# Attention and the first weight tiles interleaved, later tiles joined and weighed whole, five weight slots

## The edit

Tile 0 is loaded, decoded and weighed in three pieces of 1024 columns (gate, up, down), and its steps stand between those of attention in the orders of ScalarE and VectorE; tile 1 is decoded whole and joined and weighed in two parts; from tile 2 on join and weighing take the whole tile. TensorE's order of attention changes, y has five slots, and gate and up of a tile from 2 on wait for the whole tile.

```diff
-    CODE_SLOTS, SCALE_SLOTS, Y_SLOTS, Z_SLOTS = 3, 2, 4, 3
+    CODE_SLOTS, SCALE_SLOTS, Y_SLOTS, Z_SLOTS = 3, 2, 5, 3
+    def piece(k, p):
+        return (p * GU, (p + 1) * GU) if k == 0 else (0, cols(k))
+    def made(k, p=2):
+        return p + 1 if k == 0 else k + 3
+    def last_piece(k, p):
+        return (p * GU, (p + 1) * GU) if k == 0 else ((0, 2 * GU), (2 * GU, COLS))[p] if k == 1 else (0, cols(k))
+    def finished(k, p=2):
+        return p + 1 if k == 0 else 4 + min(p, 1) if k == 1 else k + 4
...
+            load_codes0(0)
+            load_codes0(1)
+            load_scales0(0)
+            load_scales0(1)
+            load_codes0(2)
+            load_codes(1)
+            load_scales0(2)
             load_scales(1)
+            load_codes(2)
...
             exp_k(0)
+            copy_ctxT(0)
+            copy_expkT(0)
             exp_q(0)
-            copy_ctxT(0)
+            copy_ctxT(1)
             exp_k(1)
+            make_z0(0, 0)
+            make_z0(0, 1)
+            make_y0(0, 0)
+            make_y0(0, 1)
             exp_q(1)
-            copy_ctxT(1)
-            copy_expkT(0)
             copy_expkT(1)
-            make_z0(0)
-            make_y0(0)
-            make_y1(0)
+            make_y1(0, 0)
+            make_z0(0, 2)
+            make_z3(0, 0)
+            make_y1(0, 1)
+            make_y0(0, 2)
+            make_z3(0, 1)
+            make_z0(1)
+            make_y0(1)
+            make_y1(0, 2)
+            make_y1(1)
             normalise(0)
-            make_z3(0)
+            make_z3(0, 2)
             normalise(1)
+            make_z0(2)
+            make_y0(2)
             copy_xT(0)
             copy_xT(1)
-            make_z0(1)
-            make_y0(1)
-            for k in range(1, TILES):
+            make_z3(1)
+            for k in range(2, TILES):
...
-            def join_y(k, part):
-                a, b = (0, cols(k) - N) if part == 0 else (cols(k) - N, cols(k))
+            def join_y(k, p=0):
+                a, b = last_piece(k, p)
...
             max_k(0)
+            rsum_k(0)
             dve.wait_ge(x_in[0], 16)
             stats(0, 0, xs[0])
+            shift(0, 0)
             max_k(1)
-            shift(0, 0)
             dve.wait_ge(x_in[1], 16)
             stats(0, 1, xs[1])
+            rden_q(0)
+            clip_z(0, 0)
+            rsum_k(1)
+            mask_kv(0)
             shift(0, 1)
-            rsum_k(0)
-            rden_q(0)
-            rsum_k(1)
+            clip_z(0, 1)
+            bend_z(0, 0)
+            soft_q(0)
+            bend_z(0, 1)
             rden_q(1)
-            soft_q(0)
-            mask_kv(0)
+            add_attn(0)
+            mask_kv(1)
+            join_y(0, 0)
             soft_q(1)
-            mask_kv(1)
-            clip_z(0)
-            bend_z(0)
-            add_attn(0)
+            join_y(0, 1)
+            clip_z(0, 2)
             shift(1, 0)
             add_attn(1)
+            bend_z(0, 2)
+            clip_z(1)
             shift(1, 1)
-            for part in range(2):
-                join_y(0, part)
-                weigh(0, part)
-            clip_z(1)
             bend_z(1)
-            for k in range(1, TILES):
+            weigh(0, 0)
+            weigh(0, 1)
+            join_y(0, 2)
+            weigh(0, 2)
+            clip_z(2)
+            bend_z(2)
+            join_y(1, 0)
+            weigh(1, 0)
+            join_y(1, 1)
+            weigh(1, 1)
+            for k in range(2, TILES):
                 gated(k - 2)
                 clip_z(k + 1)
                 bend_z(k + 1)
-                for part in range(2):
-                    join_y(k, part)
-                    weigh(k, part)
+                join_y(k)
+                weigh(k)
...
             turn_ctx(0)
+            turn_expk(0)
             turn_ctx(1)
-            turn_expk(0)
             denominators(0)
+            k_times_v(0)
             turn_expk(1)
+            turn_rden(0)
             denominators(1)
-            k_times_v(0)
-            turn_rden(0)
+            attend(0)
             k_times_v(1)
             turn_rden(1)
-            attend(0)
             attend(1)
...
             def gate_up(k):
-                pe.wait_ge(w_ready, k + 1)
...
+                    pe.wait_ge(w_ready, finished(k, g) if k == 0 else finished(k, 0))
```

More of the change, by code:

```diff
@@ L55, in xattn_ffn, with loads @@
     assert C == P and N == 2 * WIDE and B == 2 and COLS == 2 * GU + N and HALF_COLS == GU + N and 2 * T == WIDE
-    CODE_SLOTS, SCALE_SLOTS, Y_SLOTS, Z_SLOTS = 3, 2, 4, 3
+    CODE_SLOTS, SCALE_SLOTS, Y_SLOTS, Z_SLOTS = 3, 2, 5, 3
     def cols(k):
         return COLS if k < FULL else HALF_COLS
+    def piece(k, p):
[6 more added lines that the diff above has]
+        return p + 1 if k == 0 else 4 + min(p, 1) if k == 1 else k + 4
+    def loads(k, slots):
+        return k // slots + (1 if k % slots else 0)
     with ExitStack() as st:
@@ L95, in xattn_ffn @@
         inter = [sb(f"inter{s}", [P, T]) for s in range(2)]
-        ctxT = [ys[2][:, b * N:(b + 1) * N] for b in range(B)]
-        expk = [ys[3][:, b * N:(b + 1) * N] for b in range(B)]
-        rdenw = [a[:, B * N:(B + 1) * N] for a in (ys[2], ys[3])]
+        ctxT = [ys[3][:, b * N:(b + 1) * N] for b in range(B)]
+        expk = [ys[4][:, b * N:(b + 1) * N] for b in range(B)]
+        rdenw = [a[:, B * N:(B + 1) * N] for a in (ys[3], ys[4])]
         expkT = cs
@@ L108, in xattn_ffn @@
         pCtxT, pExpkT = [pair[0], pair[1]], [pair[2], pair[0]]
-        pRdenT, pAttn, pX2T = [pair[1], pair[2]], [pair[0], pair[1]], [pair[2], pair[3]]
+        pRdenT, pAttn, pX2T = [pair[2], pair[1]], [pair[0], pair[1]], [pair[2], pair[3]]
         pDen = [pairs[3][:, b, 0:HT * HEADS] for b in range(B)]
-        pKV = [pairs[3][:, b, 0:P] for b in range(B)]
+        pKV = [pairs[3][:, b, P:2 * P] for b in range(B)]
         pOut = [[pairs[m][:, h, :] for h in range(2)] for m in range(B)]
@@ L130, in xattn_ffn @@
         x2_ready, x2_turned, xT_ready = sem("x2_ready"), sem("x2_turned"), sem("xT_ready")
+        code0_in, scale0_in = [sem(f"code0_in{p}") for p in range(3)], [sem(f"scale0_in{p}") for p in range(3)]
         code_in = [sem(f"code_in{s}") for s in range(CODE_SLOTS)]
@@ L137, in xattn_ffn @@
         y0_ready, y1_ready, y_joined, w_ready = sem("y0_ready"), sem("y1_ready"), sem("y_joined"), sem("w_ready")
-        y_joined1, w_ready1 = sem("y_joined1"), sem("w_ready1")
         gate_done, up_done, silu_ready = sem("gate_done"), sem("up_done"), sem("silu_ready")
@@ L158, in load_scales, with load_codes0, load_scales0 @@
                                  src[h:h + 1, :].to_broadcast([BLOCK, cols(k)])).then_inc(scale_in[k % SCALE_SLOTS], 16)
+            def load_codes0(p):
+                a, b = piece(0, p)
+                sp.dma_start(code[0][:, a:b], codes[0][:, a:b]).then_inc(code0_in[p], 16)
+            def load_scales0(p):
+                a, b = piece(0, p)
+                for h in range(2):
+                    sp.dma_start(scale[0][h * BLOCK:(h + 1) * BLOCK, a:b],
+                                 scales[0][h:h + 1, a:b].to_broadcast([BLOCK, GU])).then_inc(scale0_in[p], 16)
             for b in range(B):
@@ L162, in _ @@
                 sp.dma_start(xs[b][:, :], x[b]).then_inc(x_in[b], 16)
[L163 to L166, removed]
+            load_codes0(0)
[5 more added lines that the diff above has]
+            load_scales0(2)
             load_scales(1)
+            load_codes(2)
             for k in range(SCALE_SLOTS, TILES):
                 if k + 1 < TILES:
-                    sp.wait_ge(z2_ready, k + 2 - CODE_SLOTS)
+                    sp.wait_ge(z2_ready, made(k + 1 - CODE_SLOTS))
                     load_codes(k + 1)
-                sp.wait_ge(w_ready1, k - SCALE_SLOTS + 1)
+                sp.wait_ge(w_ready, finished(k - SCALE_SLOTS))
                 load_scales(k)
@@ L250, in prelu, with make_z0, make_y0 @@
                 return nc.scalar.activation(dst, src, ACT.Prelu, bias=b, scale=a, alpha=slope)
-            def make_z0(k):
+            def make_z0(k, p=0):
                 if k >= TILES:
                     return
-                act.wait_ge(code_in[k % CODE_SLOTS], 16 * (k // CODE_SLOTS + 1))
+                if k == 0:
+                    act.wait_ge(code0_in[p], 16)
+                else:
+                    act.wait_ge(code_in[k % CODE_SLOTS], 16 * loads(k, CODE_SLOTS))
                 if k >= Z_SLOTS:
[L258 to L262, removed]
+                    act.wait_ge(y_joined, finished(k - Z_SLOTS))
+                a, b = piece(k, p)
+                prelu(zs[k % Z_SLOTS][:, a:b], code[k % CODE_SLOTS][:, a:b], Z0).then_inc(z0_ready, 1)
+            def make_y0(k, p=0):
                 if k >= TILES:
                     return
-                n = cols(k)
-                act.wait_ge(z0_ready, k + 1)
+                a, b = piece(k, p)
+                act.wait_ge(z0_ready, made(k, p))
                 if k >= Y_SLOTS:
```

(59 more changed lines are left out.)

## The program it belongs to

```python
def xattn(q, k, v):                    # (B, 128, 1024), 8 heads of 16
    qh, kh, vh = (t.transpose(0, 2, 1).reshape(B, N, H, dh) for t in (q, k, v))
    qh, kh = softmax(qh, axis=3), softmax(kh, axis=1)
    kvs = einsum('bnhd,bnhe->bhde', kh, vh)
    return einsum('bnhd,bhde->bnhe', qh, kvs).transpose(0, 2, 3, 1).reshape(B, C, N)
def ffn(x):                            # weights NF4[codes] * scales, blocks of 64
    gate, up = einsum('bsh,ih->bsi', x, Wg), einsum('bsh,ih->bsi', x, Wu)
    return einsum('bsi,hi->bsh', silu(gate) * up, Wd)        # H 1024, I 2752
x = x + xattn(layernorm(x), ctx, ctx)
x = x + ffn(layernorm(x))
```

## The kernel as it stood

| | |
|---|---|
| Median of 3 runs | 337.07 us (336.7 to 338.34) |
| Profiled execution | 333.56 us, span of its slowest core 331.5 us |
| Spans of cores 0 to 5 | 319.3 to 326.3 us, granted clock 0.935 to 0.956 |
| Spans of cores 6 and 7 | 331.4 and 331.5 us, clock 0.845 and 0.846 |
| Slowest core, busy | PE 288.7, DVE 285.4, ACT 254.7 us |
| Its chain that ended last | PE 41%, DVE 23%, ACT 18%, issue 13% |
| Core 0, DVE busy in 30 to 45 us and 60 to 75 us | 12.72 and 14.68 us |
| Core 0, last weighing ends | about 308 us of 325.0 |

### Its profile

How to read it: one execution, slowest core, us unless ns; L and a number is a source line. 1 busy time by engine, 2 the same in 40 slices (tenths; PEclk the granted TensorE clock), 3 DMA queues, 4 the chain that set the end, 5 groups by cost and what they waited for, 6 DMA issues and landing times.

```text
span 331.5 us, 2678 instructions; the slowest of 8 cores (319.3 to 331.5 us)
## 1 busy us (share of the span) xinstructions
PE 288.7 (87%) x1000; PEld 205.3 (62%) x1000; DVE 285.4 (86%) x186; ACT 254.7 (77%) x127; POOL 8.8 (3%) x25
## 2 busy tenths in 40 slices
PE   2896276099799899999999999999999999979996
PEld 1893165086476575675775765865866767647762
DVE  1528778998999999999999999999999999999903
ACT  1892589996996996888978978978979879889000
POOL 2330100000000000000000000000000000000000
PEclk9969559579979998888888888888888888999999
DMA  6999949558979989879889789889798799565003
GB/s 187 296 205 352 187 168 206 174 119 261 233 243 286 199 276 286 200 261 277 198 270 258 206 260 209 265 258 225 251 285 194 260 271 221 174 148 127 2 0 128
DMA packets 7853, 71.48 MB, mean 216 GB/s; under 512 B 1184, under 2 KB 1184, under 8 KB 2208
## 3 DMA queue, kind: packets, MB, share of 16 engines
q1 hardware_dynamic: 7840, 71.31, 78.5%
HBM read 70.25 MB, written 1.05 MB: 215 GB/s over the span
## 4 chain that ended last, share of the span: by engine, by line
PE 41%; DVE 23%; ACT 18%; issue 13%; DMA 3%; POOL 0%; SPq 0%; DVEq 0%; ACTq 0%
PE pair L554 24%; PE pair L565 13%; ACT y L250 10%; DVE y L394 9%; ACT z L250 6%; DVE y L401 6%; DVE z L386 3%; DMA xs<-in_x 3%; DVE z L378 2%; PE pair L493 2%; PE pair L466 1%; PE pair L483 1%; DVE bn L336 1%; ACT xs L242 1%; ACT expq L228 0%
## 5 line engine op out<-in xcount | busy, mean ns | idle before, releaser
L554 PE MATMUL pair<-xT,y 128*128 128x256 f32 x688 | 178.5, 425 | 22.1 <-DVE y L401 22.0
L554 PEld LDWEIGHTS pair<-xT,y 128*128 128x128 f32 x688 | 146.2, 215 | 62.7 <-DVE y L401 38.3
L565 PE MATMUL pair<-y,inter 128*128 128x512 f32 (+1 forms) x176 | 88.8, 653 | 0.0
L250 ACT ACTIVATE y<-z 128x3072 f32<-128x3072 f32 (+1 forms) x22 | 59.9, 2725 | 32.8 <-PE pair L565 32.7
L394 DVE SCALAR_TENSOR_TENSOR y<-z,y 128x1024 f32<-128x1024 f32 (+1 forms) x44 | 76.1, 1730 | 3.4 <-ACT y L250 3.2
L401 DVE SCALAR_TENSOR_TENSOR y<-y,scale 128x1024 f32<-128x1024 f32 (+1 forms) x44 | 76.3, 1734 | 1.5
L386 DVE SCALAR_TENSOR_TENSOR z<-code,z 128x3072 f32<-128x3072 int32 (+1 forms) x22 | 72.8, 3310 | 0.8
L565 PEld LDWEIGHTS pair<-y,inter 128*128 128x128 f32 (+1 forms) x176 | 36.6, 208 | 38.6 <-issue 37.1
L250 ACT ACTIVATE z<-z 128x3072 f32<-128x3072 f32 (+1 forms) x22 | 59.7, 2712 | 0.3 <-DVE z L386 0.3
L250 ACT ACTIVATE z<-code 128x3072 f32<-128x3072 int32 (+1 forms) x22 | 59.6, 2711 | 0.3 <-DMA code<-in_codes 0.3
L250 ACT ACTIVATE y<-y 128x3072 f32<-128x3072 f32 (+1 forms) x22 | 59.6, 2710 | 0.0
(11 more groups left out here) (44 smaller groups left out, 73.9 us busy)
## 6 DMA issues: line engine op xcount, KB each, us to landing
code<-in_codes SPq DMA_DIRECT2D x21, 1536.0 KB, 13.4
scale<-in_scales SPq DMA_DIRECT2D x42, 768.0 KB, 10.3
cs<-in_ctx SPq DMA_DIRECT2D x2, 512.0 KB, 6.1
xs<-in_x SPq DMA_DIRECT2D x2, 512.0 KB, 8.0
code<-in_half_codes SPq DMA_DIRECT2D x1, 1024.0 KB, 12.0
scale<-in_half_scales SPq DMA_DIRECT2D x2, 512.0 KB, 6.4
out_y<-x SPq DMA_DIRECT2D x4, 256.0 KB, 2.4
```

The costliest lines, as they stand in the source:

```text
L250: return nc.scalar.activation(dst, src, ACT.Prelu, bias=b, scale=a, alpha=slope)
L554: i = pe.matmul(pGU[k % 2][:, g, :], ys[k % Y_SLOTS][:, a:a + P], xT[:, t, :], start=(t == 0), stop=(t == HT - 1))
L565: i = pe.matmul(pOut[m][h], inter[k % 2][0:rows, m * C:(m + 1) * C], ys[k % Y_SLOTS][0:rows, a + h * WIDE:a + (h + 1) * WIDE], start=(k == ...
```

## A guess before measuring

VectorE was taken to bound core 0 once tiles flow, with the slowest core nearer TensorE's limit. Front 8.5 plus middle 5.6 less end 2.2 gave 11.9 us on core 0; 10.5 was taken off, predicting 326.5 us, between 319 and 333.

## On the chip

Change in run time: -3.1%.

The changed kernel took 325.92 and 326.84 us, against 336.88 us of the kernel before (median of four runs): ratio 0.969, 95% interval 0.9607 to 0.9774.

A forecast was written before the change was run, and what follows sets the result against it.

The forecast's parts named there:

- 8.5 us: Front: tile work in attention's gaps starts tile 2's first join at about 65 us instead of 73.57, all on the path.
- The step: Front: VectorE gets tile work inside attention's gaps, idling until about 18 us and then running almost without gaps.
- The middle's 5.6 us: Middle: whole joins and weighings save VectorE 0.28 us a tile, 5.6 us over twenty tiles.
- its whole sum: Whole kernel: 11.9 us gained on core 0; 10.5 us taken off for the slowest core, with the lower clock.
- its wait: Slowest core: ScalarE waited 32.8 us for the down product to free a slot; the fifth slot ends that.
- The 2.2 us given back at the end: End: the last full tile's matmuls wait for the whole weighing instead of its first part, losing 2.2 us.
- The feared way to the other side: Front: VectorE stands behind attention's products, tile 2 comes no earlier, kernel at about 340 us; slower was given 0.07.

## Review

### Why the forecast time was right and a part of its sum was not

**The main cause of the gain is the new front; the fifth slot comes second.** Put into the kernel with four slots and two-part joins as before, the front alone took the time from 342.0 to 334.05 us on a chip with the low clock (8.0 us; 9.4 us between the fastest run of each), and from 335.79 to 321.05 us on one with a nearly whole clock, where cores compared at the same clock gained some 7 to 11 us. The forecast gave it 8.5 us. The step held: VectorE's tile work does go into attention's gaps (over the cores it idles for 12.2 to 15.0 us of the first 30, for 14.0 to 20.5 us before), and the join of tile 2, forecast at about 65 us, starts between 63 and 69 us over the cores (median 64.5) instead of between 69.3 and 76 us (median 73.3). The latest of these is the slowest core, core 0, where ScalarE waited 8.7 us for codes to land, 3.57 us of it ahead of tile 1; the forecast had no such wait. With this wait the lead on that core was small: gate and up of tile 2 started at 75.84 us, against 78.74 us on the slowest core before, and the middle gave 4.4 us more.

**The middle's 5.6 us did not come from the shorter joins.** The forecast counted 0.28 us a tile because VectorE bounds the middle at the whole clock; for the slowest core, whose clock was low, it took only 1.4 us off its whole sum. That core was already bound by TensorE before the change, busy for 49.31 of 50 us at 0.81. In the changed kernel the granted clock was 0.81 to 0.83 on every core from 150 to 200 us, TensorE was busy for 50.00 of 50 us, and the step was 12.45 us against VectorE's 12.06. On one chip the kernel with whole joins took 328.9 us and the same kernel with two-part joins 328.17 us. The size of the saving was right (with half of the down product left out TensorE was relieved and the step was 12.06 us, 0.24 us under the 12.30 us of a core before at the whole clock), but it did not lie on the path. The Trainium skill, page "VectorE: DVE Perf Modes", section on the TRN2 errata, says that an instruction on SBUF pays a fixed latency however large its tile is, which one larger instruction pays once. The trace agrees: 2.28 + 1.22 us in two parts, 3.35 us whole, 0.15 us saved.

**What the middle gained came from the fifth slot.** The forecast named its wait, ScalarE waiting 32.8 us for a down product, but gave it no term of its own. At the low clock, added to the front, the fifth slot took the time from 334.05 to 328.13 us on one chip (5.9 us; 5.1 us between the fastest run of each), 12.95 to 12.55 us a tile on one core of each. By itself in the kernel before it took 335.79 us to between 327.55 and 332.33 us, a ratio of 0.9768 (0.9589 to 0.9947). Two cores of one execution of it, one at 0.81 and one at 1.00 in the middle, ended within 0.3 us of one another: a slot more lets VectorE and ScalarE run on, so that TensorE uses the slow clock without a gap.

**The 2.2 us given back at the end did not appear.** TensorE was behind, and the last full tile was weighed before it got there: from that tile's first matmul to the end 24.2 us on the slowest core, 24.3 us before. A smaller cost came at the start instead: the median join of tile 2 moved by 8.8 us, the median start of its gate and up by 7.2 us, as TensorE waited there 0.45 to 2.01 us for the whole weighing. Where TensorE does wait for VectorE the late weighing costs far more than 2.2 us: whole joins with four slots took the kernel before from 335.79 to 354.33 us, as ScalarE then waits for a free slot, and VectorE for ScalarE for 20.0 of 200 us.

So the time was met by one term that held, one missed term (shorter joins) whose place another (the fifth slot) took, and a loss that did not come; that these made up for one another is luck. On two other chips, where the kernel before was at the low clock on all cores, the whole change took 13 to 14 us off. The feared way to the other side, VectorE standing behind attention at the front, did not happen.

**Open:** whether the changed kernel draws the low clock down on itself. On two chips the kernel before was at 0.80 to 0.86 on all cores too. On the chip where the front alone kept 0.95 or more on most cores, the changed kernel was not tried. In the first comparison it stood near 0.84 on all cores, and the profiled kernel before near 0.94 on six of eight. Nor was any of the front's parts run by itself (tile 0 in pieces, the mixed orders of ScalarE and VectorE, TensorE's order of attention), and the fifth slot's share was taken on one chip only on top of the front.

Also open is the wait for codes, for which the forecast had no term. In one execution of the changed kernel on a chip with the low clock, cores 1, 5 and 7 took 346.2 to 352.6 us, at clocks (0.83 to 0.85) like those of the others (0.83 to 0.86). On core 1 ScalarE waited 59.4 us for codes to land between 90 and 300 us, and the transfers moved 198 to 205 GB/s from 150 to 250 us; on core 0, with a span of 314.8 us, it waited 10.2 us and they moved 257 to 263 GB/s. No run shows what sets this, nor whether the whole joins bring it on.

### What to carry to other kernels

Order the work of the first tiles into the waits of the stage ahead of them: here such a lead lasted to the end, whichever engine bounded the middle. Before shortening one engine's work in a steady loop, ask which engine bounds it at the lowest clock that the traces show, since here the two clocks had different bounds, TensorE and VectorE. A merge of instructions that delays a consumer belongs with one buffer more; alone it turned a forecast saving of 0.28 us a tile into a loss of 18 us.

### What the runs showed of the hardware

```profile
core 5: us, PE busy (x) PEld busy (x) DVE busy (x) ACT busy (x) POOL busy (x), PEclk, DMA share, GB/s
100.00:120.00 20.00, 17.65 (x65) 11.91 (x64) 19.52 (x12) 16.76 (x9) 0.00 (x0) 1.00 0.96 265
...
130.00:150.00 20.00, 17.71 (x73) 13.80 (x74) 19.83 (x13) 18.68 (x9) 0.00 (x0) 1.00 0.90 266
...
core 7: us, PE busy (x) PEld busy (x) DVE busy (x) ACT busy (x) POOL busy (x), PEclk, DMA share, GB/s
100.00:120.00 20.00, 17.65 (x65) 11.88 (x65) 19.60 (x13) 16.93 (x9) 0.00 (x0) 1.00 0.95 269
...
130.00:150.00 20.00, 20.00 (x70) 15.09 (x69) 19.13 (x12) 17.73 (x8) 0.00 (x0) 0.81 0.86 251
```

Both cores had done the same work up to 120 us, TensorE busy for 17.65 of 20 us. Then cores 6 and 7 went to 0.81 and cores 4 and 5 stayed at 1.00. Gate and up of a tile take 7.14 to 7.17 us at 1.00 and 8.57 to 8.66 us at 0.81. The Trainium skill, page "TensorE: Matmul & The Clock Gate", section "Seeing it yourself", tells of a peak-current limiter that takes a whole die to 13/16 of the clock (0.81) under dense matmuls on several of its cores, and advises to budget for that. The level agrees; that the whole die falls does not agree with this execution, where one pair of a die fell and the other did not.
